# A recommendation tower on one core: the first table's ids lead SyncE's queue, and the numbers and the first table go to ScalarE's queue

### Which function is being tuned?

```python
e = jnp.stack([tbl_0[ids[:, 0]], ..., tbl_25[ids[:, 25]]], axis=1)      # (512, 26, 128)
combined = jnp.concatenate([dense_features[:, None, :], e], axis=1)     # (512, 27, 128)
interactions = jnp.einsum('bfd,bgd->bfg', combined, combined)
z = jnp.concatenate([dense_features, interactions[:, _TRIU_I, _TRIU_J]], axis=1)
h = jnp.concatenate([z, dense_features], axis=1)
h = jnp.maximum(h @ W_top1 + b_top1, 0.0)
h = jnp.maximum(h @ W_top2 + b_top2, 0.0)
y = h @ W_top3
```

### What does the change do?

SyncE's first transfer is now the ids of the first table. The transfer of `numbers` and the two halves of the first table are issued at the head of ScalarE's program, ahead of its first cast. The rest of the kernel stays as it is.

```diff
         @block.sync
         def _(sp):
-            sp.dma_start(numbers[:], numbers_d).then_inc(numbers_in, 16)
             for i in range(SEL):
                 sp.dma_start(sel_ids[:, i, :], sel_ids_d[i, :].partition_broadcast(P)).then_inc(sel_ids_in[i], 16)
-                if i == 0:
-                    sp.dma_start(sel_tbl[0][:, 0:HALF], sel_tbl_d[0][:, 0:HALF]).then_inc(first_half_in, 16)
-                    sp.dma_start(sel_tbl[0][:, HALF:KSEL], sel_tbl_d[0][:, HALF:KSEL]).then_inc(sel_tbl_in[0], 16)
-                else:
+                if i > 0:
                     if i >= 3:
                         sp.wait_ge(lo_done, 2 * (i - 2))
                     sp.dma_start(sel_tbl[i % 3][:], sel_tbl_d[i]).then_inc(sel_tbl_in[i], 16)
...
+            act.dma_start(numbers[:], numbers_d).then_inc(numbers_in, 16)
+            act.dma_start(sel_tbl[0][:, 0:HALF], sel_tbl_d[0][:, 0:HALF]).then_inc(first_half_in, 16)
+            act.dma_start(sel_tbl[0][:, HALF:KSEL], sel_tbl_d[0][:, HALF:KSEL]).then_inc(sel_tbl_in[0], 16)
             for i in range(SEL):
                 if i == 0:
                     act.wait_ge(first_half_in, 16)
```

### What did one profiled run look like?

One profiled execution on the slowest core, in us unless ns is written; L12 is line 12 of the kernel. 1 busy time (PEld: TensorE's weight loads), 2 busy tenths in 40 slices (PEclk: granted clock), 3 DMA queues, 4 the chain that ended last, 5 costly groups with the idle time before them and its releaser, 6 DMA issues. The chain is left out here.

```text
span 113.8 us, 3391 instructions
## 1 busy us (share of the span) xinstructions
PE 97.7 (86%) x1452; PEld 80.9 (71%) x1452; DVE 74.1 (65%) x138; ACT 68.8 (60%) x146; POOL 63.5 (56%) x69
## 2 busy tenths in 40 slices
PE   5936999999989799999886499999599999936991
PEld 4615787866868598787765289887599899836970
DVE  1199899999999999993005930289555904893021
ACT  4088999999999979992305802286278220991200
POOL 0777777777777767777767777776770000000000
PEclk9996799999999999999999755999999999999599
DMA  2999979878659489722112221221220000000000
GB/s 53 224 367 377 385 220 351 249 239 300 186 196 302 92 334 382 248 65 55 49 52 61 63 52 46 62 59 50 53 68 25 6 0 6 0 6 0 0 0 1
DMA packets 6526, 15.03 MB, mean 132 GB/s; under 512 B 1776, under 2 KB 2288, under 8 KB 6384
## 3 DMA queue, kind: packets, MB, share of 16 engines
q1 hardware_dynamic: 4464, 10.63, 27.5%
q0 software_dynamic: 2048, 4.20, 13.4%
HBM read 14.82 MB, written 0.00 MB: 130 GB/s over the span
## 5 line engine op out<-in xcount | busy, mean ns | idle before, releaser
L278 POOL DMA_INDIRECT rows<-in_tables,idx x64 | 63.0, 984 | 19.5 <-issue 18.9
L566 DVE TENSOR_TENSOR onehot<-sel_ids,ps_gram 128x1536 fp32r<-128x1536 int32 x20 | 35.0, 1748 | 2.3 <-DMA sel_ids<-in_sel_ids 2.3
L368 PE MATMUL ps_gram<-onehot,tbl_hi 128*128 128x512 f32 x80 | 23.8, 427 | 4.4 <-DVE onehot L566 4.3
L368 PEld LDWEIGHTS ps_gram<-onehot,tbl_hi 128*128 128x128 f32 x80 | 14.4, 197 | 10.3 <-DVE onehot L566 6.0
L325 PE MATMUL ps_l<-pairs,w_pairs 128*128 128x128 f32 x128 | 19.0, 320 | 3.1 <-DVE pairs L226 3.1
L325 PEld LDWEIGHTS ps_l<-pairs,w_pairs 128*128 128x128 f32 x128 | 18.5, 234 | 3.7 <-DVE pairs L226 3.0
L372 PE MATMUL ps_gram<-onehot,tbl_lo 128*128 128x512 f32 x80 | 20.2, 395 | 0.0
L308 PE MATMUL ps_gram<-feat 128*32 128x27 f32 x1024 | 14.5, 196 | 5.1 <-issue 4.1
L219 DVE COPY pairs<-ps_gram 32x128 f32<-32x128 f32 (+2 forms) x36 | 9.9, 275 | 12.4 <-PE ps_gram L308 11.9
L372 PEld LDWEIGHTS ps_gram<-onehot,tbl_lo 128*128 128x128 f32 x80 | 15.4, 193 | 3.4
L308 PEld LDWEIGHTS ps_gram<-feat 128*32 128x32 f32 x1024 | 12.2, 111 | 7.9 <-issue 6.7
(11 more groups left out here) (30 smaller groups left out, 52.2 us busy)
## 6 DMA issues: line engine op xcount, KB each, us to landing
sel_tbl<-in_sel_tbl SPq DMA_DIRECT2D x9, 512.0 KB, 4.2
sel_ids<-in_sel_ids SPq DMA_DIRECT2D x10, 256.0 KB, 5.1
rows<-in_tables,idx POOLq DMA_INDIRECT x64, 3.4
w_pairs<-in_w_pairs SPq DMA_DIRECT2D x1, 1024.0 KB, 7.0
sel_tbl<-in_sel_tbl SPq DMA_DIRECT2D x2, 256.0 KB, 4.3
w_dense<-in_w_dense SPq DMA_DIRECT2D x1, 512.0 KB, 4.7
w<-in_w SPq DMA_DIRECT2D x1, 512.0 KB, 8.1
dense_t<-in_dense_t SPq DMA_DIRECT2D x1, 256.0 KB, 6.5
```

The lines of the kernel that those rows point to most:

```text
L278: pool.indirect_dma_start(out=rows[c % 2][:, n, :], out_offset=None, in_=tables_d, in_offset=bass.IndirectOffsetOnAxis(ap=idx[:, col:col + ...
L368: nc.tensor.matmul(ps_sel[i], tbl_hi[i % 2][:, k, :], onehot[i % 2][:, k, :], start=(k == 0), stop=False)
L566: nc.vector.tensor_tensor(onehot[i % 2][:, k0:k1, :], sel_ids[:, i, :].unsqueeze(1).to_broadcast(shape), row_number_ps[:, k0:k1].unsqueeze ...
```

### What were the times without the change?

| | before |
|---|---|
| median of 3 runs | 115.02 us (114.16 to 119.7) |
| profiled execution | 115.64 us, span 113.8 us, mean granted clock 0.94 |
| TensorE matmul busy | 97.7 us (86%) |
| VectorE busy | 74.1 us (65%) |
| ScalarE busy | 68.8 us (60%) |
| GpSimd busy | 63.5 us (56%) |
| direct DMA queue | 10.63 MB, 27.5% of 16 engines |

### What was predicted before the run?

The prediction took the chain opening VectorE's one-hot stage as the bound: about 1.0 us gained at the start, less some 0.3 at the second table, so 0.7 off 115.02, giving 114.3 us, 8 in 10 between 112.9 and 116.1.

### Faster or slower?

The edit cost 3.9% of the run time.

The changed kernel takes 119.06 us (median of 4 runs, 117.99 to 119.64) against 114.66 us for the kernel before (4 runs, 114.16 to 119.7): a ratio of 1.039, 95% interval 1.030 to 1.048. It is slower by 3.9%, where about 0.6% faster was forecast.

A forecast was written before the change was run, and what follows sets the result against it.

The forecast's parts named there:

- The share: At the opening: the first table shares the DMA engines with the second table and its ids, so its halves gain less; unsized.
- the ids as the gate: VectorE's first one-hot starts on the first table's ids; issued 0.43 us earlier, they should land about 0.4 to 1.5 us earlier.
- The expected wait at the second table: ScalarE's wait for dense features, and VectorE's for the cast behind them, grows, taking back some 0.3 us.
- The three issues and the table load: In ScalarE's idle time until 5.89: some 2.6 us of work fits for nothing if the issues come first.
- The rival that had the table load ahead of the issues: On ScalarE: issues wait until 2.02, cast and matmuls come some 1 us later, about 116.0 us; no chance of its own.
- the rule that the one-hot stage hands a shift on to the end: VectorE runs without a gap and TensorE follows, so an earlier start counts in full at the end unless later taken back.

### Why was the prediction wrong?

**The main cause.** With the change, the first table's second half landed at 10.4 us instead of about 6.5, because ScalarE's queue shared the DMA engines with transfers of SyncE's that before had stood behind the table, above all the ids of the second table and the second table itself. VectorE waited 3.87 us for the cast of that half, and everything behind it moved by 3.84 us. With the numbers and the first table kept on ScalarE's queue, but those transfers and the dense features put behind them on the same queue, VectorE's last one-hot started at 50.79 us (49.98 in the kernel before, 54.94 in the changed one), and the ratio to the kernel before fell from 1.039 to 1.011.

**The share was named and mis-sized.** The prediction said that the first table now shares the engines with the second table and its ids, "so its halves gain less". This is the step that failed: its sum counts about 1.0 us gained at the start and nothing lost by the sharing. The halves did not gain less; their casts came 2.50 and 3.84 us later. The order of the turns could have been counted. ScalarE's queue held 128 rows for the numbers and 256 for the two halves, 384 in all. Taken in turns, 384 rows of SyncE's go beside them: the ids of table 0, the ids of table 1 and the whole second table, 128 each. So the two tables should land together, and they did: the second table at 10.24 us (issued at 1.64, landed 8.6 us later), the second half of the first at 10.4. By 8 us SyncE's queue had moved 432 packets with 1.02 MB, ScalarE's 389 packets with 0.52 MB. The Trainium skill ("DMA: Bandwidth & Descriptors", section on queues, rings and completion order) says that each DMA engine goes round between the queues that have work for it, a packet at a time; the counts in this trace, 64 and 62 packets from 6 to 7 us, agree.

**Bytes ahead of the table.** In one queue 836 KB (numbers 68, ids 256, table 512) had to move before the first table was complete. By those turns another 768 KB went ahead of it (ids of table 1, 256, and table 1, 512). At the 381 GB/s that the kernel before reached from 7 to 8 us this is an estimated 2.1 us; the second half's cast came 3.84 us later. Little of the rest lies in the opening: by 8 us both queues had moved 1.55 MB, 1.61 before, which at that rate is an estimated 0.2 us. Most of it lies at the end of the transfer. The trace records sixteen completions for each transfer, and the cast waits for all. Of the second half's, thirteen had come by 9.06 us and the last three at 9.80, 10.37 and 10.40; before, all sixteen came between 5.99 and 6.56. A lag of three parts shows earlier too: of the second table's ids thirteen completions had come by 6.72, and three came at 7.58, 8.15 and 8.18. From 8 to 10 us ScalarE's queue moved its last 43 packets and SyncE's 417, so there the count one for one no longer held. Why three of sixteen parts fell behind the traces don't show.

**What gated the first one-hot.** The prediction took the ids as the gate and counted 0.4 to 1.5 us for issuing them first. They landed 0.4 us earlier, the low end. But VectorE needs the numbers as well, and these, 68 KB which had landed 2.0 us after their issue, now took 4.4 us beside the ids. The first one-hot started at 5.45, 0.16 us later than before. With the order alone changed, all on SyncE's queue, numbers landed at 4.98 and the first one-hot started at 5.26 against 5.29: of two transfers that are both needed, putting the larger first only makes the smaller one last.

**The expected wait at the second table did not come.** The prediction took back 0.3 us there, for the dense features. In the changed kernel ScalarE reached them at 13.27 us, without a wait, since the first table had delayed it by more than they needed.

**What was right.** The three issues and the table load fitted into ScalarE's idle time: the load ran at 2.13, behind the issues. The rival that had the table load ahead of the issues, at 116.0 us, did not happen. And the rule that the one-hot stage hands a shift on to the end held, for a shift of the other sign: 3.84 us at the second step became 4.96 at the last one-hot, with TensorE's clock at 0.56 from 10 to 20 us (0.87 before) after its idle time, and 4.01 at TensorE's last group of the first dense layer over the pairs.

**Ruled out.** That ScalarE's queue is slow by itself: with SyncE held back until the first table had landed, the casts of the halves started at 6.03 and 6.69 us. That the late numbers move the one-hot stage: with the numbers alone on ScalarE's queue the last one-hot started at 50.10. With the table alone there the ratio was 1.018 and the last one-hot at 52.37, so neither move alone makes the full loss.

**A smaller cost of the late numbers.** GpSimd's gathers need the numbers, and the kernel before had no time to spare there: the seventh of sixteen groups of gathered rows landed at 46.28 us and TensorE transposed it from 46.38, without idle time. With the numbers alone on ScalarE's queue it landed at 47.17, and TensorE stood idle for 0.86 us; with the order alone changed for 0.67, and with SyncE's next transfers put behind the first table on ScalarE's queue for 0.27. In the changed kernel the rows landed at 44.07, well ahead of the transposes at 47.05, so its own loss does not come from there.

**Left open.** Why three of the sixteen parts came late. And whether the order alone, or ScalarE's queue with the later transfers behind the first table, still costs up to 1%, and how much of it through the gathers: their ratios, 1.012 (0.998 to 1.026) and 1.011 (1.000 to 1.021), leave that undecided.

### What carries over to other kernels?

In these runs one queue was a priority list, and what stood behind did not slow what stood ahead: the first table's second half was cast at 6.62 us with 1,088 KB behind it in ScalarE's queue, and at 6.69 with nothing behind it and SyncE held back. Moving an urgent transfer to a second queue gives up its place, and what it then competes with is everything that the first queue now issues earlier; count both queues row by row, and weigh rows by their size, before moving one. When an operation needs two transfers, look at which lands last, and don't count an earlier issue of one of them as a gain.

### What did the runs show of the hardware?

- Two queues shared the engines by packets and not by bytes: from 6 to 7 us 64 packets against 62 carried 0.23 and 0.11 MB; with the second table in 2 KB rows, 96 against 84 carried 0.17 and 0.15 MB.
- Direct transfers that started from rest built up slowly: in the kernel before 132, 166 and 254 GB/s in the microseconds from 2 to 5, and 381 from 7 to 8. With SyncE held until 7.0 us it happened again, 127 and 92 GB/s from 8 to 10 us and 342 from 10 to 11; the hold cost VectorE 3.7 us of waiting at the second table.
- A transfer lands with the last of its sixteen completions: in the changed kernel thirteen of the first table's second half had come by 9.06 us, the last at 10.40.
- A small transfer was late in company: the numbers landed 2.0 us after their issue at the head of the only busy queue, and 3.9 to 4.8 us after it at the head of ScalarE's queue, with the ids of the first table beside them.
